# Graph network layer on one core: another order of the tasks of a step on TensorE, ScalarE and VectorE, and four y buffers

## The chip, the cores and the metric

The kernel runs on one core of a Trainium2 chip. The metric is the device time of one execution in microseconds (us), lower is better; the times given are medians over runs.

## What is computed

One layer of message passing over a graph of N = 50000 nodes and E = 25000 edges with H = 128 features, all float32, with a residual and a layer norm at the end. `dst` is sorted. Cut to what matters:

```python
em = concat([x[src], x[dst]], -1)                       # [E, 256]
em = relu(layer_norm(em @ msg_w + msg_b, msg_g, msg_beta)) * edge_weight[:, None]
msgs = segment_sum(em, dst, N)
counts = segment_sum(ones((E, 1)), dst, N)
messages = msgs / (counts + 1e-8) * (counts > 0)
gate = sigmoid(x @ gate_w + gate_b)
combined = concat([x, messages], -1)                    # [N, 256]
h_new = relu(layer_norm(combined @ upd_w + upd_b, upd_g, upd_beta))
new = gate * h_new + (1 - gate) * x
out = plain_layer_norm(x + new)                         # no gain, no bias
```

## The kernel before

The edges stand in 49 groups of 512 (four tiles of 128), the nodes in 98 blocks of 512, two blocks (b = 0 and 1) to each number k from 0 to 48. Every engine runs its own program, and they meet by semaphores. After a head, which handles the first three groups, a walk of steps follows (`walk`, at the top of the kernel; step number `at.c`). In a step each engine calls a list of tasks. `edge(task, at, lag)` calls a task for edge group `at.c - lag` if there is one, `node(task, at, lag, b)` calls it for block b of k = `at.c - lag`. The lists are written out by hand, and their order is the order in which an engine works: an engine never passes a task that waits. All of them are in `step(at)` of each engine; ScalarE has a list of its own, `after_last_edge`, for steps from 49 on.

An edge group g goes through these tasks. GpSimd gathers the rows of x for both ends of the edges (L490, eight indirect DMAs of a tile each, four slots of `pair_rows`). TensorE transposes them into `ps_e` (`src_transposes`, `dst_transposes`, L787), ScalarE copies them to `xsT` and `xdT`. TensorE multiplies by the message weights into `ps_z` (`message`, a bias L780, then L804 and L806). ScalarE squares with a row sum (`z_squares`, L560), then Ln and Exp give `z_rstd`. VectorE scales (`z_norm`, L1115, `zn`), TensorE transposes back into the first half of `ps_e` (`message_transposes`, L813), ScalarE applies gain, shift and relu (`emT_of`, L575), TensorE multiplies by the message half of the update weights (`message_update`, L819, one step later), VectorE scales by the edge weight over the count and adds the target's number as a column (`rows`, L1122 and L1123, `msg_rows`), and SyncE stores them in HBM (`store_rows`, L420).

`src_transposes` waits for emT of the group before, as both use the first half of `ps_e`; `message_update` waits for the same emT.

A block of nodes (k, b) goes through these. SyncE loads x (`load_x`, L383) and a window of stored message rows (`load_window`, L401, two DMAs for a block), which it may do once the rows of group k + 1 are stored. VectorE compares the window's numbers with the block's (`one_hots`, L1130, `onehot`). TensorE transposes x (`x_transposes`, L827), ScalarE copies it (`xT_of`, L581), and TensorE adds x times its weights (L841, with the gate as column 129) and onehot times window (L843) in `ps_u`, in two halves (`first_update`, `other_update`). ScalarE: squares with a row sum in the same halves (`first_squares`, `other_squares`, L586), gate (`gates`, L602), Ln (`u_ln_of`, L607), Exp (`u_rstd_of`, L612), scaling in halves (`first_norms`, `other_norms`, L619, `un`). Each half of an update waits until `un` of the same half of the block before has been read out of `ps_u`. TensorE transposes (`update_transposes`, L858), ScalarE applies gain, shift and relu (`hT_of`, L632), TensorE transposes back (`back_transposes`, L865, `ps_h`), VectorE forms y (`residual`, L1139 and L1144), its statistics (`y_halves`, L1151), a chain of eight small instructions (`sums`, L1161 to L1181), ScalarE Ln and Exp (`y_ln_of` L637, `y_rstd_of` L642), VectorE the output (`result`, L1196), and SyncE stores it (`store_out`, L416).

SyncE's list in a step is: load x of block 1, store out of block 0, store message rows, load x of block 0, store out of block 1, then the windows of both blocks. Since `u_ln`, `u_rstd` and `un` of a block need each other's result, each of them waits for the one before.

```python
def edge(task, at, lag):
    g = at.back(lag)
    if g.inside(HEAD, EG):
        task(g)
def node(task, at, lag, b):
    k = at.back(lag)
    if k.inside(0, NK):
        task(k, b)
```

## Time and profile before

| what | value |
|---|---|
| timed runs, us | 592.34 median of 3 (590.38 to 594.76) |
| span of the profiled execution, first to last instruction, us | 588.6 |
| its own time outside the span | not recorded; the median of the runs stands 3.7 above the span |
| TensorE, matmuls busy, us | 547.6 (93%) |
| TensorE, weight loads busy, us | 522.5 (89%) |
| ScalarE busy, us | 532.3 (90%) |
| VectorE busy, us | 523.8 (89%) |
| GpSimd busy, us | 377.5 (64%) |
| HBM read, written | 75.73 MB, 38.97 MB |

Engines are named PE (matmul), PEld (weight load), DVE (VectorE), ACT (ScalarE), POOL (GpSimd), SP (SyncE). Starts are us from the start of the span. Instructions of one engine overlap a little in this trace, so the distance from one start to the next tells more than the durations. A wait can lie inside that overlap, and then no idle time is shown.

### The profile page before, as it was taken

How to read it: one execution, taken by the hardware profiler on the slowest of the kernel's cores; microseconds unless marked ns; L12 is line 12 of the kernel's file. 1: busy time of each engine (PE TensorE's matmuls, PEld its weight loads, DVE VectorE, ACT ScalarE, POOL GpSimd, SP SyncE). 2: the span in 40 equal slices, each digit the busy share in tenths (PEclk: the TensorE clock that was granted, in tenths of full speed). 3: DMA queues.
4: the chain of work that ended last, by engine and by line, in shares of the span. 5: the costliest groups of instructions: out<-in, count | busy, mean ns of one | idle time of the engine just before them, and what ended most of it. 6: DMA issues, size and time to landing. Idle time of an engine off the chain costs nothing.

```text
span 588.6 us, 17200 instructions
## 1 busy us (share of the span) xinstructions
PE 547.6 (93%) x4636; PEld 522.5 (89%) x4636; DVE 523.8 (89%) x2406; ACT 532.3 (90%) x2504; POOL 377.5 (64%) x396
## 2 busy tenths in 40 slices
PE   3858999999999999999999999999999999999771
PEld 1748999999999999999999999999999999999661
DVE  5962799999999999999999999999999999999987
ACT  0435999999999999999999999999999999999882
POOL 5777777777777777777777777777777767100000
PEclk9997999999999999999999999999999999999996
DMA  4447689889888888798888888888888888756642
GB/s 118 102 93 193 164 206 228 226 205 233 213 211 225 211 220 229 196 234 219 209 233 214 211 234 202 219 232 207 223 220 212 224 212 211 205 142 179 168 122 72
DMA packets 194236, 115.91 MB, mean 197 GB/s; under 512 B 16141, under 2 KB 187606, under 8 KB 194134
## 3 DMA queue, kind: packets, MB, share of 16 engines
q1 hardware_dynamic: 179008, 87.95, 54.8%
q0 software_dynamic: 12544, 25.72, 20.2%
q10 hardware_dynamic: 2582, 1.08, 0.7%
q8 instruction: 40, 0.66, 0.5%
q14 instruction: 62, 0.51, 0.3%
HBM read 75.73 MB, written 38.97 MB: 195 GB/s over the span
## 4 chain that ended last, share of the span: by engine, by line
PE 62%; ACT 23%; DMA 6%; issue 4%; DVE 4%; SPq 1%; DVEq 0%; ACTq 0%
PE ps_u L841 10%; PE ps_u L843 10%; PE ps_z L819 7%; ACT squares L586 5%; PE ps_z L806 5%; PE ps_z L804 5%; PE ps_t L858 5%; PE ps_e L787 5%; ACT un L619 5%; PE ps_x L827 5%; PE ps_h L865 4%; ACT hT L632 3%; PE ps_e L813 3%; DMA window<-rows_scratch 3%; ACT squares L560 3%
## 5 line engine op out<-in xcount | busy, mean ns | idle before, releaser
L490 POOL DMA_INDIRECT pair_rows<-in_x,gather_idx x384 | 369.5, 962 | 120.0 <-issue 114.4
L841 PE MATMUL ps_u<-u_x_gate,xT 128*128 128x129 f32 x760 | 151.1, 281 | 4.5 <-issue 3.7
L843 PE MATMUL ps_u<-window,onehot 128*128 128x128 f32 x760 | 146.6, 274 | 0.0
L841 PEld LDWEIGHTS ps_u<-u_x_gate,xT 128*128 128x128 f32 x760 | 115.1, 191 | 7.9 <-issue 5.7
L843 PEld LDWEIGHTS ps_u<-window,onehot 128*128 128x128 f32 x760 | 115.5, 192 | 0.0
L1196 DVE TENSOR_SCALAR out_rows<-y,y_small,y_rstd 128x128 f32<-128x128 f32 x392 | 109.1, 350 | 2.8 <-ACT y_rstd L642 2.8
L1144 DVE SCALAR_TENSOR_TENSOR y<-ps_h,gate_small,x_rows 128x128 f32<-128x128 f32 x392 | 109.6, 341 | 1.5 <-PE ps_h L865 1.5
L619 ACT ACTIVATE un<-ps_u,u_rstd 128x128 f32<-128x128 f32 x380 | 109.4, 378 | 1.7
L586 ACT ACTIVATE squares<-ps_u 128x128 f32<-128x128 f32 x380 | 106.4, 309 | 3.8 <-PE ps_u L843 3.7
L586 ACT ACTIVATION_READ_ACCUMULATOR squares<-ps_u 128x1 f32 x380 | 89.5, 241 | 0.0
L1151 DVE BATCH_NORM_STATS2 y_stats<-y 128x6 f32<-128x128 f32 x392 | 84.5, 276 | 0.0
L632 ACT ACTIVATE hT<-ps_t,columns 128x512 f32<-128x512 f32 x98 | 78.5, 801 | 0.6
L1130 DVE SCALAR_TENSOR_TENSOR onehot<-window,const_in 128x512 f32<-128x512 f32 x98 | 72.7, 742 | 6.6 <-DMA window<-rows_scratch 6.5
L806 PE MATMUL ps_z<-weights,xdT 128*128 128x128 f32 x392 | 75.8, 275 | 0.0
L804 PE MATMUL ps_z<-weights,xsT 128*128 128x128 f32 x392 | 75.7, 275 | 0.0
L804 PEld LDWEIGHTS ps_z<-weights,xsT 128*128 128x128 f32 x392 | 63.2, 191 | 1.8
L581 ACT COPY xT<-ps_x 128x512 f32<-128x512 f32 x98 | 60.9, 622 | 3.4 <-PE ps_x L827 3.4
L858 PE MATMUL ps_t<-const_in,un 128*128 128x128 f32 x392 | 59.0, 273 | 3.3 <-ACT un L619 3.3
L819 PEld LDWEIGHTS ps_z<-weights,emT 128*128 128x128 f32 x392 | 48.2, 194 | 14.5 <-ACT emT L575 14.5
L819 PE MATMUL ps_z<-weights,emT 128*128 128x128 f32 x392 | 57.6, 291 | 3.0 <-ACT emT L575 2.2
L865 PE MATMUL ps_h<-const_in,hT 128*128 128x128 f32 x392 | 59.3, 274 | 0.9 <-ACT hT L632 0.9
L827 PE MATMUL ps_x<-const_in,x_rows 128*128 128x128 f32 x392 | 59.4, 274 | 0.5 <-DMA x_rows<-in_x 0.5
(141 smaller groups left out, 1042.8 us busy)
## 6 DMA issues: line engine op xcount, KB each, us to landing
x_rows<-in_x SPq DMA_DIRECT2D x98, 256.0 KB
out<-out_rows SPq DMA_DIRECT2D x98, 256.0 KB
window<-rows_scratch SPq DMA_DIRECT2D x196, 112.9 KB
rows_scratch<-msg_rows SPq DMA_DIRECT2D x49, 258.0 KB
pair_rows<-in_x,gather_idx POOLq DMA_INDIRECT x384
const_in<-in_constants ACTq DMA_DIRECT2D x1, 570.0 KB, 8.3
rows_scratch<-pad_rows SPq DMA_DIRECT2D x5, 64.5 KB, 4.2
const_in<-in_constants SPq DMA_DIRECT2D x1, 320.0 KB
```

Source lines behind the costliest of these rows:

```text
L490: return nc.gpsimd.indirect_dma_start(rows[:, j * P:(j + 1) * P], None, x, bass.IndirectOffsetOnAxis(ap=offsets, axis=0))
L586: last = nc.scalar.activation(squares[:, b, j * P:(j + 1) * P], u_tile(k, b, j, P), ACT.Square, accum_out=u_square[b][:, j:j + 1])
L619: last = nc.scalar.activation(un[b][:, j * P:(j + 1) * P], u_tile(k, b, j, P), ACT.Copy, scale=u_rstd[b][:, j:j + 1])
L632: nc.scalar.activation(hT[b][:], ps_t[:], ACT.Relu, bias=columns[:, 3:4], scale=columns[:, 2:3]).then_inc(hT_ready, 1)
L804: nc.tensor.matmul(tile(ps_z, j), tile(xsT[g.c % 2], j), w_src, start=False, stop=False, skip_group_check=True)
L806: last = nc.tensor.matmul(tile(ps_z, j), tile(xdT[g.c % 2], j), w_dst, start=False, stop=True, skip_group_check=True)
L819: last = nc.tensor.matmul(tile(ps_z, j), tile(emT[g.c % 2], j), u_msg, start=True, stop=True)
L827: last = nc.tensor.transpose(tile(ps_x, j), tile(x_rows[slot], j), ident)
L841: nc.tensor.matmul(u_tile(k, b, j, ROW), tile(xT[b], j), u_x_gate[:], start=True, stop=False, skip_group_check=True)
L843: last = nc.tensor.matmul(u_tile(k, b, j, P), tile(onehot[b], j), window[slot][:, j * ROW:j * ROW + P], start=False, stop=True, skip_group ...
L1144: last = v.scalar_tensor_tensor(y[b][:, cols], ps_h[:, cols], gates[:, 1, j:j + 1], x_rows[2 * (k.c % 2) + b][:, cols], ALU.mult, ALU.add)
L1196: last = v.tensor_scalar(out_rows[b][:, cols], y[b][:, cols], y_small[b][:, 5, j:j + 1], y_rstd[b][:, j:j + 1], ALU.subtract, ALU.mult)
```

## The change

The lists of tasks of a step are put in another order on TensorE, ScalarE (both lists) and VectorE. `y` gets four buffers in place of two, indexed by the parity of k and by b. SyncE's and GpSimd's lists, all instructions and all semaphores stay, apart from `xT` of block 0 in the last steps, which is now called in the step in which it is used.

```diff
-        y = [sb(f"y{s}", [P, 512]) for s in range(2)]
+        y = [sb(f"y{s}", [P, 512]) for s in range(4)]
...
             def after_last_edge(at):
+                if at.c > EG:
+                    node(gates, at, 4, 1)
+                if at.c > EG:
+                    node(u_ln_of, at, 4, 1)
+                node(xT_of, at, 3, 0)
                 node(u_rstd_of, at, 4, 1)
-                if at.c == EG:
-                    node(xT_of, at, 3, 0)
                 node(first_norms, at, 4, 1)
                 node(other_norms, at, 4, 1)
+                node(y_ln_of, at, 5, 1)
+                node(y_rstd_of, at, 5, 1)
                 node(first_squares, at, 3, 0)
-                node(y_ln_of, at, 5, 1)
                 node(hT_of, at, 4, 1)
-                node(y_rstd_of, at, 5, 1)
+                node(y_ln_of, at, 4, 0)
                 node(other_squares, at, 3, 0)
+                node(u_ln_of, at, 3, 0)
                 node(xT_of, at, 3, 1)
                 node(gates, at, 3, 0)
-                node(u_ln_of, at, 3, 0)
                 node(u_rstd_of, at, 3, 0)
...
                 node(first_squares, at, 3, 1)
-                node(y_ln_of, at, 4, 0)
+                node(y_rstd_of, at, 4, 0)
                 node(hT_of, at, 3, 0)
-                node(y_rstd_of, at, 4, 0)
                 node(other_squares, at, 3, 1)
-                node(xT_of, at, 2, 0)
-                node(gates, at, 3, 1)
-                node(u_ln_of, at, 3, 1)
...
             def step(at):
+                node(x_transposes, at, 3, 0)
                 node(back_transposes, at, 4, 0)
                 edge(dst_transposes, at, 0)
+                edge(src_transposes, at, 0)
                 edge(message_update, at, 1)
-                edge(src_transposes, at, 0)
...
                 node(other_update, at, 3, 1)
-                node(x_transposes, at, 2, 0)
                 edge(message_transposes, at, 0)
...
-                    last = v.scalar_tensor_tensor(y[b][:, cols], ps_h[:, cols], gates[:, 1, j:j + 1],
-                                                  x_rows[2 * (k.c % 2) + b][:, cols], ALU.mult, ALU.add)
+                    last = v.scalar_tensor_tensor(y[slot][:, cols], ps_h[:, cols], gates[:, 1, j:j + 1],
+                                                  x_rows[slot][:, cols], ALU.mult, ALU.add)
...
                 node(y_halves, at, 4, 1)
+                sums(at, 4, 1)
                 node(one_hots, at, 2, 0)
                 edge(rows, at, 0)
-                sums(at, 4, 1)
                 node(residual, at, 3, 0)
-                node(one_hots, at, 2, 1)
-                node(result, at, 4, 1)
                 node(y_halves, at, 3, 0)
                 sums(at, 3, 0)
+                node(result, at, 4, 1)
+                node(one_hots, at, 2, 1)
```

Of ScalarE's list for the other steps the rows below show the part that the prediction speaks of. The line numbers of the changed kernel are two lower than those of the kernel before. A number behind a name is the buffer.

ScalarE, in the middle of a step of the walk, before: from the second half of squares of block 0 to the squares of the message (`u_ln`, `u_rstd`, `un` are the chain of block 0's norm, `xT1` the copied x of block 1, `gate_exp` the gate).

```order
L586 ACTIVATE squares,u_square0<-ps_u 128x128 x2
L581 COPY xT1<-ps_x 128x512
L602 ACTIVATE gate_exp0<-ps_u,gate_bias 128x4
L607 ACTIVATE u_ln0<-u_square0 128x4
L612 ACTIVATE u_rstd0<-u_ln0 128x4
L619 ACTIVATE un0<-ps_u,u_rstd0 128x128 x4
L560 ACTIVATE squares,z_square<-ps_z 128x128 x4
```

And in the changed kernel:

```order
L586 ACTIVATE squares,u_square0<-ps_u 128x128 x2
L642 ACTIVATE y_rstd1<-y_ln1 128x4
L607 ACTIVATE u_ln0<-u_square0 128x4
L581 COPY xT1<-ps_x 128x512
L612 ACTIVATE u_rstd0<-u_ln0 128x4
L602 ACTIVATE gate_exp0<-ps_u,gate_bias 128x4
L619 ACTIVATE un0<-ps_u,u_rstd0 128x128 x4
L560 ACTIVATE squares,z_square<-ps_z 128x128 x4
```

`u_ln0` moved ahead of `xT1`, and `gate_exp0` behind `u_rstd0`: before, the three instructions of the norm stood directly behind each other, now one of another chain stands between each two. `y_rstd1` moved from ahead of the second half of squares to behind it.

TensorE, from the end of one step to the first update of the next, before (`x_rows` is the x block that is transposed, `zn` the scaled message, `pair_rows` the gathered rows, `emT` the finished message):

```order
L827 MATMUL ps_x<-const_in,x_rows2 128x128 x4
L813 MATMUL ps_e<-const_in,zn1 128x128 x4
L865 MATMUL ps_h<-const_in,hT0 128x128 x4
L787 MATMUL ps_e<-const_in,pair_rows2 128x128 x4
L819 MATMUL ps_z<-weights,emT1 128x128 x4
L787 MATMUL ps_e<-const_in,pair_rows2 128x128 x4
L841 MATMUL ps_u<-u_x_gate,xT0 128x129
```

And in the changed kernel:

```order
L811 MATMUL ps_e<-const_in,zn1 128x128 x4
L825 MATMUL ps_x<-const_in,x_rows2 128x128 x4
L863 MATMUL ps_h<-const_in,hT0 128x128 x4
L785 MATMUL ps_e<-const_in,pair_rows2 128x128 x8
L817 MATMUL ps_z<-weights,emT1 128x128 x4
L839 MATMUL ps_u<-u_x_gate,xT0 128x129
```

The transposes of x moved behind those of the message, and the four source transposes joined the four target ones, ahead of the message update.

VectorE, from the output of block 0 on, before (`y_small` and `gate_small` are the small sums, `onehot0` the comparison for the next block 0):

```order
L1196 TENSOR_SCALAR out_rows0<-y0,y_small0,y_rstd0 128x128 x4
L1151 BN_STATS y_stats1<-y1 128x6 x4
L1130 SCALAR_TENSOR_TENSOR onehot0<-window2,const_in 128x512
L1122 TENSOR_TENSOR msg_rows1<-ps_z,weight_col 128x4x128
L1123 COPY msg_rows1<-dst_col 128x4
L1161 TENSOR_SCALAR gate_small0<-gate_exp0 128x4
L1167 TENSOR_TENSOR y_small1<-y_stats1 128x4
L1168 SCALAR_TENSOR_TENSOR y_small1<-gate_small1,y_stats1 128x4
```

And in the changed kernel:

```order
L1194 TENSOR_SCALAR out_rows0<-y2,y_small0,y_rstd0 128x128 x4
L1149 BN_STATS y_stats1<-y3 128x6 x4
L1159 TENSOR_SCALAR gate_small0<-gate_exp0 128x4
L1165 TENSOR_TENSOR y_small1<-y_stats1 128x4
L1166 SCALAR_TENSOR_TENSOR y_small1<-gate_small1,y_stats1 128x4
L1170 RECIPROCAL gate_small0<-gate_small0 128x4
L1173 SCALAR_TENSOR_TENSOR y_small1<-y_small1 128x4
L1174 TENSOR_TENSOR y_small1<-y_small1,y_stats1 128x4
L1176 SCALAR_TENSOR_TENSOR y_small1<-y_small1,y_stats1 128x4
L1179 TENSOR_TENSOR y_small1<-y_small1 128x4
L1128 SCALAR_TENSOR_TENSOR onehot0<-window2,const_in 128x512
L1120 TENSOR_TENSOR msg_rows1<-ps_z,weight_col 128x4x128
```

The small sums of block 1 moved ahead of `onehot0` and `msg_rows`. The next place on VectorE, before, from the comparison for block 1 on:

```order
L1130 SCALAR_TENSOR_TENSOR onehot1<-window1,const_in 128x512
L1196 TENSOR_SCALAR out_rows1<-y1,y_small1,y_rstd1 128x128 x4
L1151 BN_STATS y_stats0<-y0 128x6 x4
L1161 TENSOR_SCALAR gate_small1<-gate_exp1 128x4
L1167 TENSOR_TENSOR y_small0<-y_stats0 128x4
```

And in the changed kernel, from the end of the sums on:

```order
L1179 TENSOR_TENSOR y_small0<-y_small0 128x4
L1194 TENSOR_SCALAR out_rows1<-y1,y_small1,y_rstd1 128x128 x4
L1128 SCALAR_TENSOR_TENSOR onehot1<-window1,const_in 128x512
L1137 SCALAR_TENSOR_TENSOR gate_small1<-gate_small1 128x4
L1142 SCALAR_TENSOR_TENSOR y3<-ps_h,gate_small1,x_rows3 128x128 x4
```

The output of block 1, `out_rows1`, stood ahead of the statistics of block 0 and now stands behind its sums.

## Rows read from the trace of the kernel before

**Rows 1.** Busy time of each engine in four stretches, 100 to 500 us.
```profile
sum 400.00, PE 398.78 PEld 386.18 DVE 374.65 ACT 396.86 POOL 301.35; mean PE 99.70 PEld 96.54 DVE 93.66 ACT 99.21 POOL 75.34
```

**Rows 2.** Timeline: start, duration, instruction; the first and last message update.
```profile
60.51 1.16 PE L819 MATMUL ps_z<-weights,emT 128*128 128x128 f32 x8
...
546.40 1.16 PE L819 MATMUL ps_z<-weights,emT 128*128 128x128 f32 x8 [0.45 <-ACT emT L575]
```

**Rows 3.** The chain of waits, 300 to 322 us: start, us, what.
```profile
308.79 1.16 PE ps_z L819 x8
...
310.39 0.30 PE ps_u L841 x2
310.69 0.22 PE ps_u L843 x2
...
319.55 1.16 PE ps_z L819 x8
```

**Rows 4.** Who waited for whom, 100 to 500 us: total, times, longest.
```profile
PEld ps_z L819 <- ACT emT L575: 9.4, 37, 0.3
DVE zn L1115 <- ACT z_rstd L570: 8.1, 34, 0.4
DVE onehot L1130 <- DMA window<-rows_scratch: 5.8, 14, 1.1
```

**Rows 5.** Timeline of ScalarE inside a step.
```profile
302.98 0.38 ACT L602 ACTIVATE gate_exp<-ps_u,gate_bias 128x4 f32<-128x4 f32 x1
...
303.14 0.31 ACT L607 ACTIVATE u_ln<-u_square 128x4 f32<-128x4 f32 x1
...
303.48 0.20 ACT L612 ACTIVATE u_rstd<-u_ln 128x4 f32<-128x4 f32 x1
...
303.72 1.14 ACT L619 ACTIVATE un<-ps_u,u_rstd 128x128 f32<-128x128 f32 x4
...
308.62 0.21 ACT L607 ACTIVATE u_ln<-u_square 128x4 f32<-128x4 f32 x1
308.72 0.27 ACT L602 ACTIVATE gate_exp<-ps_u,gate_bias 128x4 f32<-128x4 f32 x1
308.87 0.22 ACT L612 ACTIVATE u_rstd<-u_ln 128x4 f32<-128x4 f32 x1
308.98 0.58 ACT L581 COPY xT<-ps_x 128x512 f32<-128x512 f32 x1
```

**Rows 6.** Timeline of VectorE inside a step.
```profile
299.85 0.16 DVE L1123 COPY msg_rows<-dst_col 128x4 f32<-128x4 f32 x1
...
301.71 0.74 DVE L1130 SCALAR_TENSOR_TENSOR onehot<-window,const_in 128x512 f32<-128x512 f32 x1
...
302.37 1.11 DVE L1196 TENSOR_SCALAR out_rows<-y,y_small,y_rstd 128x128 f32<-128x128 f32 x4
...
303.40 0.86 DVE L1151 BATCH_NORM_STATS2 y_stats<-y 128x6 f32<-128x128 f32 x4
...
304.18 0.33 DVE L1161 TENSOR_SCALAR gate_small<-gate_exp 128x4 f32<-128x4 f32 x1
...
309.14 0.75 DVE L1130 SCALAR_TENSOR_TENSOR onehot<-window,const_in 128x512 f32<-128x512 f32 x1 [0.25 <-DMA window<-rows_scratch]
...
309.99 0.69 DVE L1122 TENSOR_TENSOR msg_rows<-ps_z,weight_col 128x512 f32<-128x512 f32 x1
...
310.60 0.17 DVE L1123 COPY msg_rows<-dst_col 128x4 f32<-128x4 f32 x1
...
311.46 1.12 DVE L1144 SCALAR_TENSOR_TENSOR y<-ps_h,gate_small,x_rows 128x128 f32<-128x128 f32 x4
```

**Rows 7.** Timeline of SyncE's queue in the same step.
```profile
303.51 0.37 SPq L416 DMA_DIRECT2D out<-out_rows  x1
304.15 1.99 SPq L401 DMA_DIRECT2D window<-rows_scratch  x4
```

**Rows 8.** Who VectorE waited for, 526 to 589 us.
```profile
DVE out_rows L1196 <- ACT y_rstd L642: 2.8, 7, 0.5
```

18 lines of the change are left out of this document (9 added, 9 removed).

## The prediction

> **What bounds the kernel now.** I read the page first: three engines are busy for nine tenths of the span each, so no single one stands out. Then the busy time by stage: between 100 and 500 us TensorE's matmuls cover 99.7% of the time, ScalarE 99.2%, VectorE 93.7% [rows 1]. The middle of the kernel is a loop of equal steps, each working on one group of edges and on two blocks of nodes of earlier steps. The message update (L819) comes once in a step: it starts at 60.51 us and for the last time at 546.40 [rows 2], and these are steps 4 and 49, so 45 steps took 485.9 us, 10.80 each. An undisturbed one takes 10.76 (308.79 to 319.55) [rows 3].
>
> Next, what TensorE loses inside a step, in the chain of waits: the eight matmuls of L819 take 1.16 us where two matmuls take 0.22, so 0.89 would do: 0.27 is a wait. The first update after it shows 0.30 for 0.22 [rows 3]. The table of waits names the first: weight loads of L819 waited for emT, 9.4 us in 37 steps of the stage [rows 4]. So TensorE's own work is 10.76 - 0.27 - 0.08 - 0.02 = about 10.38 us in a step.
>
> emT is late because ScalarE is. Its starts show no gap, but two of its small instructions wait for the one before them and the wait lies inside the overlap: u_ln starts 0.34 before u_rstd, u_rstd 0.24 before un [rows 5]. The same two, where other work follows, take 0.10 and 0.11 (308.62 to 308.72, 308.87 to 308.98) [rows 5]. So 0.37 us of every step are dependency waits on ScalarE, and its own work is 10.76 - 0.37 = about 10.39.
>
> The third loop is a memory round: msg_rows are written on VectorE, stored, read back as windows, and compared in onehot, and behind onehot stand the next msg_rows. msg_rows end at 300.01, the window load is issued at 304.15, onehot starts at 309.14 after 0.25 us of waiting for it [rows 6, 7]. Without the wait VectorE would have arrived at 308.89, so it tolerates 8.89 us from msg_rows to the landed window. The table of waits says how often that wasn't enough: 14 of the 37 steps of the stage, 5.8 us, 0.41 each [rows 4].
>
> **The change part by part.** No instruction is added or removed in the steps; only orders and y's buffers differ.
>
> ScalarE's order in a step. xT now stands between u_ln and u_rstd of block 0, and gates between u_rstd and un. This takes away the 0.24 and 0.13 above the 0.10 and 0.11 of covered ones: ScalarE falls from 10.76 to 10.39. What is late next on it: it would reach the second half of squares of block 0 some 0.1 before TensorE has finished that update, which costs nothing while TensorE sets the pace. Splitting un around xsT, and squares around hT, moves as much work as it brings forward; no price between -0.05 and +0.05, I take 0.
>
> TensorE's order. x_transposes goes from the end of a step, before the message transposes, to the head of the next; source transposes now come before the message update, and both wait for emT. Between the message transposes and the first waiter there were two groups of four transposes (0.88 us), now there are three (1.32), so emT has 0.44 us more to be ready. In exchange zn must be ready 0.44 earlier. In the trace zn follows ScalarE: VectorE waited for z_rstd in 34 of the 37 steps, 8.1 us [rows 4]. ScalarE, 0.37 us lighter ahead of the squares of z, is there 0.37 earlier, which leaves 0 to 0.07. With both, TensorE's 0.35 of waits would go, and the step would be 10.38 to 10.45; I take 10.42 for the handovers.
>
> VectorE's order. The small sums of block 1 (0.8 us, from 310.60, a copy included, to 311.46 [rows 6]) move ahead of onehot and msg_rows; result of block 1 moves behind residual, y_stats and sums of block 0. Two consequences. First, onehot loses its slack against the first update: it ended at 309.89 and the update began at 310.39 [rows 3, 6], 0.5 us; now it arrives 0.8 later and the first update stands directly behind it. So each window that lands late delays TensorE in full, where before the half microsecond swallowed it. Second, SyncE's queue: the window loads stand behind the store of out, which waits for result of block 1. After msg_rows stood sums, residual, onehot (0.66) and result; now residual, y_stats (0.78), sums and result [rows 6]. That is 0.12 later, with the handovers 0.2; but the load also waits for the store of msg_rows to land, so in part of the steps nothing moves. I take 0.14 (bounds 0 and 0.22).
>
> Now the memory round in the new order: msg_rows end 1.67 after onehot starts (309.14 to 310.77, with the update's end in it) [rows 6]. At 10.42 a step, the window may take 10.42 - 1.67 - 0.14 = 8.61 us by the old measure. 38% of the steps were beyond 8.89, by 0.41 on average; against 8.61 they are 0.69 over, 0.26 us on the mean of all steps, and those between 8.61 and 8.89 add some 0.04. So 10.42 + 0.30 = 10.72 while gathers run. GpSimd's gathers stop near 500 us and windows then land early; for the last five of the 45 steps I take 10.42. Mean 10.69. Bounds: 10.42 in all (no late window) and 10.76 (nothing gained). Sum: 45 x (10.80 - 10.69) = 4.8 us less, between 17 and 0.
>
> The last steps. Behind the last edge group VectorE has the most work; it stood idle for y_rstd seven times, 2.8 us [rows 8]. The new order for ScalarE brings y_ln and y_rstd of block 1 right behind the sums, and on VectorE result of block 1 has three tasks in between. I take 2.6 of the 2.8 as gone (bounds 0.5 and 3.5, the latter if the onehots' new place shortens the last steps too). The cover: VectorE is then at its own work, about 8.7 us of a step that took 9.6, and TensorE and ScalarE have less.
>
> Four y buffers: same instructions and bytes, other addresses. Result of a block can now stand behind residual of the next one. It costs nothing; without it the new order of VectorE would still be free of overwriting in my reading, so I give it no gain.
>
> Sum: 4.8 + 2.6 = 7.4 us of the profiled execution's span of 588.6, so 581.2. The timed runs have a median of 592.34, 3.7 above that span; carried over, 584.9.
>
> A rule that speaks against it: the rows have ScalarE busy for 99.2% [rows 1]. The Trainium skill ("Perfetto Trace Analysis", section Identifying the Most-Contended Engine) takes occupancy of ScalarE as a fair measure of how near it is to its limit, and for TensorE asks for the weight loads' busy share in place of the matmuls'. By it ScalarE has under 0.1 us of room in a step, and TensorE, at 96.5% of weight loads [rows 1], 0.37. The second agrees with my 0.35; the first would deny the gain, and stands below as the second rival.
>
> **The rivals.**
> 1. The memory round is no limit. For it: over half of the steps had the window in time. Against it: 14 waits with more slack than there will be. Then 45 x 0.38 = 17.1, with 2.6 of the end 19.7: 572.6 us.
> 2. ScalarE has no room: what looks like a wait between u_ln, u_rstd and un is the cost of small instructions wherever they stand. For it: no gap in its row. Against it: 0.10 and 0.11 for the same two in the same step. The step stays 10.8 and only the end gains 2.6: 589.7. The page of the Trainium skill named above, "Perfetto Trace Analysis", would give this.
> 3. Slower: the memory round grows. Result of block 1 needs y_rstd, which ScalarE now computes behind the second half of squares, and that waits for TensorE. Laid end to end from onehot's end, y_rstd is there after 0.1 + 0.89 + 0.44 + 0.89 (two half updates and four transposes) + 0.05 + 0.51 + 0.2 = 3.1 us, and result is due after 0.1 + 0.77 (msg_rows) + 1.03 + 0.78 + 0.78 = 3.5: a room of 0.4, which handovers and a late window can eat. If result waits 0.3 us, out's store and behind it all four window loads go out 0.5 later than now. The round's middle, taken as 8.75 (a little under the 8.89), becomes 9.25; with 1.67 and 0.1 for the spread a step is 11.0: 45 x 0.2 = 9 slower, less 2.6: 598.7. It decides from 0.2 us of such waiting on.
>
> **How the numbers follow.** Forecast 0.45, first rival 0.25, second 0.20, third 0.10. The likeliest: 584.9 us, its own range 580 to 589. For 8 in 10: 573 takes in nearly all of the first rival's full gain, 593 the second rival and some loss. A measurement of this kernel tells about 1% (5.9 us) from no change. Faster by over 1% (under 586.4): 0.7 of the forecast, all of the first rival: 0.57. Slower: the third, 0.10. Within 1%: 0.33.
>
> **What would show it.** The distance of L819's starts: 10.7 with some steps at 10.4 (right), 10.4 throughout (first rival), 10.76 (second). u_ln to u_rstd apart by an xT, with the next starts closing up. emT no longer in the table of waits for TensorE, but onehot or the window's DMA in the chain of waits. Window loads issued about 4.3 us after msg_rows end. No y_rstd waits before result behind 548 us. It would be wrong in its base if TensorE still waited for emT or began to wait for zn, and wrong in the end if VectorE's wait there only changed its name.

## The result, and the profile after

The changed kernel takes 601.75 us (median of 4 runs, 598.28 to 604.09), the kernel before on the same chip 592.74 (4 runs, 590.38 to 594.76). The ratio is 1.0146, 95% interval 1.0103 to 1.0189: slower by about 9 us, where 7.4 us less were forecast.

Its profiled execution took 604.09 us with a span of 602.3, so 1.8 us lie outside. By that, before's span of 588.6 belongs to its run of 590.38, the fastest, and not to the median: of the 3.7 us that the prediction carried over, 1.9 were variation between runs.

In the timeline of TensorE (start, duration, instruction, and the wait ahead of it) stand here the message update that ends TensorE's head, and those of steps 4 and 49:

```profile
51.37 1.86 PE L817 MATMUL ps_z<-weights,emT 128*128 128x128 f32 x7 [0.87 <-ACT emT L575]
65.70 1.06 PE L817 MATMUL ps_z<-weights,emT 128*128 128x128 f32 x8
...
559.62 1.16 PE L817 MATMUL ps_z<-weights,emT 128*128 128x128 f32 x8
```

The last two answer to [rows 2] and cut the span in three: 65.7 us to step 4 (before 60.5), 493.9 for the 45 steps (485.9), 42.7 behind (42.2). The 45 steps hold 8.0 us of the loss: 10.98 us a step instead of 10.80. The first 5.2 are hardly an effect of the new orders: 4.2 are there already at the update that ends the head (51.37, in before 47.14), in work ahead of the walk that the change doesn't touch. Run e15_tail_yrstd below, whose orders are those of the changed kernel up to step 48, reaches step 4 at 61.38, and in the other runs that point lies anywhere from 60.6 to 64.4. So 8.5 us are the change's, which fits the 9.0 between the medians.

Where a step loses time is told by the busy time between 100 and 500 us, then by the table of waits for the same stretch (total, times, longest):

```profile
sum 400.00, PE 389.19 PEld 379.39 DVE 375.48 ACT 391.45 POOL 295.12; mean PE 97.30 PEld 94.85 DVE 93.87 ACT 97.86 POOL 73.78
```

```profile
PEld ps_u L839 <- issue: 17.0, 33, 1.3
DVE msg_rows L1120 <- PE ps_z L817: 17.0, 33, 0.7
...
PE ps_u L839 <- issue: 9.9, 29, 1.2
DVE onehot L1128 <- DMA window<-rows_scratch: 3.1, 4, 1.6
...
DVE zn L1113 <- ACT z_rstd L570: 0.8, 5, 0.2
```

Against [rows 1] TensorE and ScalarE both lost, 2.4 and 1.4 points: a third thing paces them. Against [rows 4], TensorE's wait for emT is gone, as forecast; zn hardly waits for z_rstd any more either, but in a slower step both had more time, so this row doesn't show why. The window's DMA, which was to grow, is named 4 times instead of 14. Two waits come once in nearly every step: TensorE's weight loads stand still before an update, 33 times and 17.0 us (its matmuls 29 times, 9.9 us), and this is new; and VectorE before msg_rows, 33 times and 17.0 us, where before had 24 times and 10.2. "Issue" names nobody, because that wait is for several things. So the two engines must be read side by side. First the chain of waits (start, us, what):

```profile
302.83 0.26 issue
303.08 0.46 PE ps_u L839 x2
303.54 0.22 PE ps_u L841 x2
...
305.54 0.44 PE ps_e L811 x4
...
306.85 0.87 PE ps_e L785 x8
307.72 0.89 PE ps_z L817 x8
```

Then the timeline of VectorE, with TensorE's next update as its last row:

```profile
302.24 0.74 DVE L1128 SCALAR_TENSOR_TENSOR onehot<-window,const_in 128x512 f32<-128x512 f32 x1
...
308.65 0.69 DVE L1120 TENSOR_TENSOR msg_rows<-ps_z,weight_col 128x512 f32<-128x512 f32 x1 [0.50 <-PE ps_z L817]
...
312.13 1.14 DVE L1194 TENSOR_SCALAR out_rows<-y,y_small,y_rstd 128x128 f32<-128x128 f32 x4
313.19 0.74 DVE L1128 SCALAR_TENSOR_TENSOR onehot<-window,const_in 128x512 f32<-128x512 f32 x1
...
314.04 0.46 PE L839 MATMUL ps_u<-u_x_gate,xT 128*128 128x129 f32 x2 [0.32 <-issue]
```

This is a loop. The onehot of block 1, now the last task of VectorE's step, ends at 302.98, and TensorE's update of block 1 starts 0.1 later, after 0.26 of standing still. From there TensorE has a fixed row of work, both halves of the update with the transposes of un between them, transposes of the message, of x, back transposes, eight gathered ones, message update: 303.08 to 308.61, 5.53 us. At 308.65 msg_rows can start, after a wait of 0.50, and VectorE has its own fixed row down to the next onehot of block 1 (msg_rows, y, y_stats, sums, result, onehot): 5.28 us to 313.93. With the two handovers, 10.96 us from update to update (303.08 to 314.04). Neither engine is full, and nothing that they do is late by its own list.

ScalarE's small instructions closed up as the prediction expected (its timeline):

```profile
300.65 0.21 ACT L607 ACTIVATE u_ln<-u_square 128x4 f32<-128x4 f32 x1
300.76 0.57 ACT L581 COPY xT<-ps_x 128x512 f32<-128x512 f32 x1
301.22 0.21 ACT L612 ACTIVATE u_rstd<-u_ln 128x4 f32<-128x4 f32 x1
301.33 0.25 ACT L602 ACTIVATE gate_exp<-ps_u,gate_bias 128x4 f32<-128x4 f32 x1
301.48 1.14 ACT L619 ACTIVATE un<-ps_u,u_rstd 128x128 f32<-128x128 f32 x4
```

Each start follows by the 0.1 to 0.46 that the instruction ahead needs; the 0.34 and 0.24 of [rows 5] are gone. Under the loop this brought the kernel nothing.

### The profile page after: what moved, and what is told of

It is laid out like the page before. It is cut to its first block, busy times and chain, and to the rows that moved or that the text cites. A ratio compares the mean times of both kernels' runs of the same rounds, so it can differ in the third digit from the quotient of the medians.

```text
span 602.3 us, 17200 instructions
## 1 busy us (share of the span) xinstructions
PE 547.7 (91%) x4636; PEld 526.2 (87%) x4636; DVE 532.4 (88%) x2406; ACT 534.4 (89%) x2504; POOL 379.4 (63%) x396
## 4 chain that ended last, share of the span: by engine, by line
PE 79%; DVE 8%; DMA 4%; issue 4%; ACT 3%; POOL 1%; SPq 1%; DVEq 0%; ACTq 0%
PE ps_u L839 14%; PE ps_u L841 12%; PE ps_z L817 7%; PE ps_z L804 7%; PE ps_e L785 7%; PE ps_z L802 7%; PE ps_x L825 6%; PE ps_h L863 6%; PE ps_t L856 6%; PE ps_e L811 3%; DMA x_rows<-in_x 3%; PE ps_z L778 2%; DVE out_rows L1194 2%; DVE y_stats L1149 2%; DVE y L1142 1%
## 5 line engine op out<-in xcount | busy, mean ns | idle before, releaser
L619 ACT ACTIVATE un<-ps_u,u_rstd 128x128 f32<-128x128 f32 x380 | 115.8, 385 | 0.1
L586 ACT ACTIVATE squares<-ps_u 128x128 f32<-128x128 f32 x380 | 103.1, 283 | 13.7 <-PE ps_u L841 11.5
L586 ACT ACTIVATION_READ_ACCUMULATOR squares<-ps_u 128x1 f32 x380 | 79.7, 211 | 0.0
L804 PE MATMUL ps_z<-weights,xdT 128*128 128x128 f32 x392 | 77.5, 280 | 0.0
L802 PE MATMUL ps_z<-weights,xsT 128*128 128x128 f32 x392 | 77.4, 280 | 0.0
L802 PEld LDWEIGHTS ps_z<-weights,xsT 128*128 128x128 f32 x392 | 64.9, 196 | 1.9
L560 ACT ACTIVATE squares<-ps_z 128x128 f32<-128x128 f32 x196 | 52.6, 312 | 11.5 <-PE ps_z L804 11.1
L804 PEld LDWEIGHTS ps_z<-weights,xdT 128*128 128x128 f32 x392 | 61.2, 197 | 0.0
L581 ACT COPY xT<-ps_x 128x512 f32<-128x512 f32 x98 | 56.2, 574 | 3.1 <-PE ps_x L825 3.0
```

The costliest lines, as they stand in the source:

```text
L586: last = nc.scalar.activation(squares[:, b, j * P:(j + 1) * P], u_tile(k, b, j, P), ACT.Square, accum_out=u_square[b][:, j:j + 1])
L619: last = nc.scalar.activation(un[b][:, j * P:(j + 1) * P], u_tile(k, b, j, P), ACT.Copy, scale=u_rstd[b][:, j:j + 1])
L802: nc.tensor.matmul(tile(ps_z, j), tile(xsT[g.c % 2], j), w_src, start=False, stop=False, skip_group_check=True)
L804: last = nc.tensor.matmul(tile(ps_z, j), tile(xdT[g.c % 2], j), w_dst, start=False, stop=True, skip_group_check=True)
```

## The experiments

The length of a step is taken as in the prediction, from starts of the message update: "mean" over the 45 steps, "plain" is the length that comes most often (two numbers: it changes between them). "End" is what lies behind the last one. Each ratio compares with the kernel before, timed beside the run; its medians there lay between 592.0 and 594.9, so the ratios compare better than the times.

| run | built from | us | ratio (95%) | plain | mean | end |
|---|---|---|---|---|---|---|
| kernel before | | 592.74 | | 10.76 | 10.80 | 42.2 |
| changed kernel | | 601.75 | 1.0146 (1.0103 to 1.0189) | 10.92 | 10.98 | 42.7 |
| e1_hot_early | changed | 598.37 | 1.0094 (1.0062 to 1.0126) | 10.68 | 10.90 | 43.8 |
| e2_pe_back | changed | 614.34 | 1.0380 (1.0348 to 1.0413) | 11.23 | 11.23 | 42.6 |
| e3_dve_back | changed | 618.12 | 1.0442 (1.0407 to 1.0477) | 11.30 | 11.25 | 47.7 |
| e4_dve_only | before | 602.26 | 1.0161 (1.0129 to 1.0194) | 10.87/10.93 | 10.93 | 47.0 |
| e5_result_early | changed | 597.39 | 1.0052 (1.0030 to 1.0075) | 10.68 | 10.82 | 47.3 |
| e6_pe_only | before | 597.85 | 1.0049 (1.0016 to 1.0081) | 10.87/10.93 | 10.95 | 42.4 |
| e7_act_only | before | 608.94 | 1.0253 (1.0219 to 1.0288) | 11.19 | 11.19 | 42.2 |
| e8_chain | before | 594.20 | 0.9994 (0.9969 to 1.0020) | 10.74 | 10.79 | 42.3 |
| e9_xhead | before | 591.88 | 0.9972 (0.9947 to 0.9998) | 10.74 | 10.76 | 42.2 |
| e10_xhead_chain | before | 588.47 | 0.9889 (0.9847 to 0.9930) | 10.67 | 10.76 | 42.3 |
| e11_pe_chain | before | 598.40 | 1.0042 (1.0009 to 1.0075) | 10.91 | 10.92 | 42.6 |
| e12_tail_only | before | 600.90 | 1.0114 (1.0041 to 1.0187) | 10.75 | 10.83 | 48.3 |
| e13_hot_late | before | 643.07 | 1.0857 (1.0812 to 1.0902) | 11.80 | 11.78 | 49.3 |
| e14_dve_chain | before | 602.41 | 1.0180 (1.0131 to 1.0229) | 10.75/10.93 | 10.94 | 45.1 |
| e15_tail_yrstd | changed | 598.31 | 1.0096 (1.0058 to 1.0134) | 10.92 | 10.96 | 41.6 |

### Is the loop through onehot of block 1 the cause

Theory A was this loop. Theory B, the memory round of the prediction's third rival, in which result of block 1 holds back the window loads. e1_hot_early takes the onehot out of the loop's end and leaves result where it is:

```diff
                 node(residual, at, 3, 0)
+                node(one_hots, at, 2, 1)
                 node(y_halves, at, 3, 0)
                 sums(at, 3, 0)
                 node(result, at, 4, 1)
-                node(one_hots, at, 2, 1)
```

> The changed kernel with one edit: VectorE makes the onehot of block 1 right behind the residual of block 0, as before, and not last in its step. Theory A (a loop: this onehot ends late, TensorE's first update of block 1 waits for it, all that follows on TensorE up to the message update is late, and VectorE's msg_rows, y, y_stats, sums, result and onehot stand behind that update; 5.4 us on TensorE and 5.5 on VectorE make 10.92): the loop loses y_stats, sums and result, 2.6 us, and no longer sets the step. The step falls from 10.92 to between 10.4 and 10.7 us, TensorE's waits before the first update (27 us in all) fall below 8, and the time is 0.98 to 0.99 of the kernel before. Theory B (the memory round sets the step, since the window loads stand behind result of block 1): result comes 0.66 us later still, so the step stays at 10.9 or grows to 11.2, ratio 1.01 to 1.03. Theory C (ScalarE's new order is at fault): the step stays at 10.92, ratio 1.01 to 1.015.

e5_result_early brings result forward too, and the y_rstd that it needs:

```diff
                 node(residual, at, 3, 0)
+                node(one_hots, at, 2, 1)
+                node(result, at, 4, 1)
                 node(y_halves, at, 3, 0)
                 sums(at, 3, 0)
-                node(result, at, 4, 1)
-                node(one_hots, at, 2, 1)
```

> The changed kernel with VectorE's second half of the step as before (residual of block 0, onehot of block 1, result of block 1, y_stats and sums of block 0) and y_rstd of block 1 ahead of the second half of squares as before; the small sums of block 1 stay ahead of onehot and msg_rows. Theory A+B (two causes: the loop over the onehot of block 1, and the memory round, whose window loads stand behind result of block 1): the onehot is early and the window loads go out 4.2 us after msg_rows end, as before, not 5.1 as with the early onehot alone. The step is 10.4 to 10.7 with few longer ones, mean under 10.75, ratio 0.98 to 0.995. Theory D (the order without the early result and onehot costs more elsewhere, as the kernel with VectorE's old order, 11.25 a step, suggests): the loop from msg_rows over VectorE's tasks to zn and over TensorE to the message update is 7.2 + 3.2 = 10.4 us here, where it is 8.0 + 3.2 = 11.2 with the sums behind msg_rows. If instead the early result and onehot made that kernel slow, this one has 11.2 a step as well, ratio 1.04.

Two successive message updates in e1_hot_early, then the telling row of its table of waits (100 to 500 us):

```profile
390.44 1.06 PE L817 MATMUL ps_z<-weights,emT 128*128 128x128 f32 x8
401.12 1.06 PE L817 MATMUL ps_z<-weights,emT 128*128 128x128 f32 x8
```

```profile
DVE onehot L1128 <- DMA window<-rows_scratch: 7.3, 12, 1.0
```

Plain steps fell from 10.92 to 10.68, below the plain steps of before: the loop paced the changed kernel. But the mean fell only from 10.98 to 10.90, still above the 10.80 of before, since onehot now waited for the window 12 times, 7.3 us, where the loop had hidden all but 4 of such waits. So theory A had the cause of the plain step, and its ratio of 0.98 to 0.99 was missed. The window loads were issued on average 5.13 us after msg_rows here, 4.52 in the changed kernel, 4.23 in before. In e5 they went out after 3.94, the earliest of these, and 8 waits of 6.2 us were still there, with a mean of 10.82. So B is half right: with the loop gone, the memory is next, and how early the loads go out decides a part of it only. The 45 steps of e5 are within 1 us of before's; what its total has lost beside that lies in the last steps (47.3 us for 42.2), which are taken up below.

e13_hot_late is the counter-test: the kernel before, its old orders and four y buffers, with this one task moved to the end of VectorE's step.

```diff
                 node(residual, at, 3, 0)
-                node(one_hots, at, 2, 1)
                 node(result, at, 4, 1)
                 node(y_halves, at, 3, 0)
                 sums(at, 3, 0)
+                node(one_hots, at, 2, 1)
```

> The kernel before with four y buffers and one task moved: VectorE makes the onehot of block 1 last in its step, behind the sums of block 0, and not right behind the residual of block 0. TensorE's, ScalarE's and the rest of VectorE's order stay. Theory A (the loop over this onehot): msg_rows 0.7, sums 0.8, y 1.1, result 1.0, y_stats 0.8, sums 0.8, onehot 0.75 are 5.9 us on VectorE; the first update of block 1 up to the message update 5.2 us on TensorE, its wait for emT with it: 11.0 to 11.3 us a step, TensorE waits before the first update of block 1, ratio 1.025 to 1.045. If this onehot had slack enough, the step stays at 10.76 and the ratio at 1.0.

Its chain of waits, and its timeline of VectorE:

```profile
303.89 0.83 issue
304.73 0.46 PE ps_u L841 x2
```

```profile
303.88 0.75 DVE L1130 SCALAR_TENSOR_TENSOR onehot<-window,const_in 128x512 f32<-128x512 f32 x1
...
310.12 0.69 DVE L1122 TENSOR_TENSOR msg_rows<-ps_z,weight_col 128x512 f32<-128x512 f32 x1 [1.33 <-PE ps_z L819]
...
315.68 0.75 DVE L1130 SCALAR_TENSOR_TENSOR onehot<-window,const_in 128x512 f32<-128x512 f32 x1
```

One task in another place costs 1.04 us a step and 8.6% of the kernel (7 of these 51 us lie in the last steps). Theory A had said 11.0 to 11.3 us a step, so it had the mechanism and too small a size. The four y buffers were never run by themselves, but VectorE's instructions on them are as long here as in before (341 and 343 ns for one of y, 742 and 746 for onehot). The same loop closes: TensorE from 304.73 to just ahead of msg_rows at 310.12, 5.4 us, VectorE from there to the end of the onehot at 316.43, 6.3 (the sums of block 1 lie in it too in the old order, and a wait of result for y_rstd), and 0.1 to the next update. The two onehots stand 11.80 apart. TensorE stands still 0.83 us and VectorE 1.33 in the step.

### Each engine's order alone, and each taken back

The other question was whether one of the three orders carries a gain. e2_pe_back and e3_dve_back are the changed kernel with one engine's old list; e4_dve_only, e6_pe_only and e7_act_only are the kernel before with one new list (e4 with the four y buffers; e7 without `after_last_edge`). The edits are those of the diff of the change.

```diff
@@ e2_pe_back: the changed kernel
-                node(x_transposes, at, 3, 0)
                 node(back_transposes, at, 4, 0)
                 edge(dst_transposes, at, 0)
-                edge(src_transposes, at, 0)
                 edge(message_update, at, 1)
+                edge(src_transposes, at, 0)
...
                 node(other_update, at, 3, 1)
+                node(x_transposes, at, 2, 0)
                 edge(message_transposes, at, 0)
@@ e3_dve_back: the changed kernel
                 node(y_halves, at, 4, 1)
-                sums(at, 4, 1)
                 node(one_hots, at, 2, 0)
                 edge(rows, at, 0)
+                sums(at, 4, 1)
                 node(residual, at, 3, 0)
+                node(one_hots, at, 2, 1)
+                node(result, at, 4, 1)
                 node(y_halves, at, 3, 0)
                 sums(at, 3, 0)
-                node(result, at, 4, 1)
-                node(one_hots, at, 2, 1)
```

> The changed kernel with TensorE's old order. Theory A: between the first update of block 1 and the end of the message update there are four source transposes less, 0.44 us, so the loop is 10.48; with a wait for emT that may come back (0.27) the step is 10.5 to 10.75, ratio 0.99 to 1.0. Theory B: 10.9 as in the changed kernel, the memory round doesn't go over these transposes, ratio 1.01 to 1.015. Theory C: 10.92, the same.

> The changed kernel with VectorE's old order (TensorE's and ScalarE's new ones and four y buffers stay). Theory A: the loop over the onehot of block 1 is gone, step 10.4 to 10.7, ratio 0.98 to 0.99. Theory B: result of block 1 is early again and the window loads too, the same 10.4 to 10.7. Theory C: the step stays at 10.92, ratio 1.01 to 1.015.

> The kernel before with VectorE's new order and four y buffers alone. Theory A: TensorE's old order gives a loop of 10.48 and ScalarE's old order a step of 10.76 of its own, so 10.76 to 10.85 in the middle, and the last steps are up to 1 us longer altogether: ratio 1.0 to 1.01. Theory B: the step is 10.9 or more, ratio 1.01 to 1.02. Theory C: 10.76, ratio 1.0.

> The kernel before with TensorE's new order alone. Loop over zn: msg_rows, sums, y, onehot, result, y_stats, sums, y, zn are 8.0 us on VectorE, and on TensorE message transposes, x transposes, back transposes, eight gather transposes and the message update 3.2 us, 0.88 more than before. So 11.2 to 11.3 us a step, ratio 1.04, with TensorE waiting for zn and VectorE for the message update. If ScalarE's new order were the cause in the kernel with VectorE's old order, this one stays at 10.76, ratio 1.0.

> The kernel before with ScalarE's new order in the steps up to 48 alone. The copy xsT stands between the halves of un, and with TensorE's old order it waits for the source transposes that stand behind the message update: the second half of un, the transposes of un and hT are late. 11.0 to 11.3 us a step, ratio 1.02 to 1.04. If the loss with TensorE's old order came from VectorE's new order, this one is at 10.4 to 10.76, ratio 0.98 to 1.0.

All five are slower than before, and e2 and e3 slower than the changed kernel. Theory A, the loop through onehot alone, had forecast plain steps of 10.5 to 10.75 for e2, 10.4 to 10.7 for e3 and 10.76 to 10.85 for e4, and missed all three: with one order taken out, another circle closes. The orders interlock: none is a gain alone, and the changed kernel gets worse without TensorE's or without VectorE's. ScalarE's alone was not taken back. What closes in e6_pe_only stands in its timeline (VectorE and TensorE):

```profile
304.96 0.69 DVE L1122 TENSOR_TENSOR msg_rows<-ps_z,weight_col 128x512 f32<-128x512 f32 x1 [0.93 <-PE ps_z L819]
...
311.81 0.68 DVE L1115 TENSOR_TENSOR zn<-ps_z,z_rstd 128x512 f32<-128x512 f32 x1
...
312.54 0.66 PE L813 MATMUL ps_e<-const_in,zn 128*128 128x128 f32 x4 [0.30 <-DVE zn L1115]
...
315.88 0.69 DVE L1122 TENSOR_TENSOR msg_rows<-ps_z,weight_col 128x512 f32<-128x512 f32 x1 [0.33 <-PE ps_z L819]
```

Another circle, 10.92 us round (11.2 to 11.3 were expected, with 8.0 for VectorE's part): VectorE from msg_rows to the end of zn, 304.96 to 312.49, 7.5 us with sums of both blocks in it; TensorE from the message transposes to the end of the message update, 3.3. The new TensorE order has lengthened that second part by 0.88 us, as four transposes of x and four of the sources now stand in it. VectorE's new order takes the sums of block 1 (0.8 us) out of the first part, since they now stand ahead of msg_rows: that is what should make TensorE's new order bearable. e3_dve_back lacks it in the same way, and has a stall more, result of block 1 behind a y_rstd that comes late (table of waits):

```profile
PEld ps_e L811 <- DVE zn L1113: 23.2, 36, 0.7
...
DVE out_rows L1194 <- ACT y_rstd L642: 10.5, 35, 0.3
```

And e7_act_only, ScalarE's new list alone:

```profile
DVE out_rows L1196 <- ACT y_rstd L642: 23.9, 35, 0.7
...
ACT xsT L550 <- PE ps_e L787: 12.2, 36, 0.3
```

xsT now stands between the two halves of un and needs the source transposes, which TensorE still makes after the message update; un's second half, and with it the transposes of un, wait behind it. e2_pe_back shows the same wait (12.0 us in 35 steps). And y_rstd of block 1 now stands behind the second squares, while VectorE's old list has result of block 1 early. Which of the two costs how much was not separated.

### Which wait held the kernel before

The prediction took the wait for emT as ScalarE's doing. e8_chain does only ScalarE's chain, e9_xhead only the x transposes, e10_xhead_chain both:

```diff
@@ e8_chain: ScalarE, the kernel before
-                node(xT_of, at, 3, 1)
-                node(gates, at, 3, 0)
                 node(u_ln_of, at, 3, 0)
+                node(xT_of, at, 3, 1)
                 node(u_rstd_of, at, 3, 0)
+                node(gates, at, 3, 0)
@@ e9_xhead: TensorE, the kernel before
+                node(x_transposes, at, 3, 0)
                 node(back_transposes, at, 4, 0)
...
                 node(other_update, at, 3, 1)
-                node(x_transposes, at, 2, 0)
                 edge(message_transposes, at, 0)
```

> The kernel before with one edit of ScalarE's order: u_ln, xT of block 1, u_rstd, gates, un in place of xT, gates, u_ln, u_rstd, un. Theory S (0.37 us of a step are dependency waits on ScalarE, and ScalarE sets the 10.76): the step falls to 10.4 to 10.6, TensorE's wait for emT goes, ratio 0.975 to 0.99. Rival (what looks like a wait is the cost of small instructions wherever they stand): 10.76, ratio 1.0. Rival B (the memory round, 8.8 + 1.6 us on average, takes over): steps of 10.4 with many of 10.8 to 11.5 among them, mean 10.6 to 10.8, ratio 0.985 to 1.0.

> The kernel before with one edit of TensorE's order: the x transposes of block 0 stand at the head of a step in place of before the message transposes; the message update stays ahead of the source transposes. Theory P (TensorE waited for emT because only 0.88 us of work stood between the message transposes and the update, whatever ScalarE did; with 1.32 us the wait goes, and then ScalarE's own 10.76 sets the step): 10.73 to 10.78, no gain, ratio 0.995 to 1.002, TensorE idle in other places. Theory Q (TensorE alone sets the step): 10.4 to 10.5, ratio 0.975 to 0.985.

> The edit of TensorE's order of the run before and the edit of ScalarE's order (u_ln, xT, u_rstd, gates, un) together, all else as in the kernel before. Theory P (two limits of nearly the same size, TensorE with the wait for emT at 10.74 and ScalarE with its dependency waits at 10.76, so that lifting one shows nothing): only both together shorten the step, to 10.4 to 10.55 where the window is in time; with the memory round (8.8 + 1.6 us on average) a mean of 10.5 to 10.7, ratio 0.98 to 0.995. Rival (ScalarE has no room): 10.73 to 10.78, ratio 1.0. Rival (the loop over zn, which must now be ready 0.44 us earlier): 10.6 to 10.9 in all steps, ratio 0.99 to 1.01.

Table of waits of e8_chain, then of e9_xhead:

```profile
PEld ps_z L819 <- ACT emT L575: 8.6, 37, 0.2
```

```profile
PEld ps_e L813 <- DVE zn L1115: 10.7, 37, 0.4
```

Why easing ScalarE alone changes so little stands in the traces of before. The chain of waits has TensorE's transposes of the message, and the timeline has emT of the same step:

```profile
307.47 0.44 PE ps_e L813 x4
```

```profile
307.94 0.80 ACT L575 ACTIVATE emT<-ps_e,columns 128x512 f32<-128x512 f32 x1
```

emT starts 0.03 us behind the end of its transposes (307.91) and ends at 308.74, and the message update starts at 308.79 [rows 3]. So ScalarE was at most 0.03 late for it. TensorE has only eight transposes (0.88 us) in between; the last four start at 308.18, and without a wait the update would have followed 0.44 later, at 308.62, before emT was there.

And of e10_xhead_chain:

```profile
DVE onehot L1130 <- DMA window<-rows_scratch: 13.2, 22, 1.7
...
PEld ps_e L813 <- DVE zn L1115: 0.8, 5, 0.2
```

With ScalarE's chain covered, TensorE still waits for emT in all 37 steps and a step takes 10.74 instead of 10.76. With more time for emT (e9) that wait turns into one for zn, 10.74 again. Only both together take nearly all of both waits away, 10.67, and then the windows are next: 22 waits, 13.2 us, mean 10.76. The 10.4 to 10.55 that were expected of the pair did not come. Its timeline of ScalarE and its chain of waits show two things that are left:

```profile
204.85 0.29 ACT L586 ACTIVATION_READ_ACCUMULATOR squares<-ps_u 128x1 f32 x1
205.17 0.21 ACT L607 ACTIVATE u_ln<-u_square 128x4 f32<-128x4 f32 x1
```

```profile
209.47 0.61 PE ps_e L813 x4
```

With xT no longer ahead of it, u_ln stands directly behind the squares whose sum it needs, and starts 0.32 behind the last of them, where another instruction follows after 0.09. So this edit (in e8, e10, e11 and e14) takes away 0.37 of dependency waits and puts 0.23 back. In the changed kernel y_rstd stands in that place. And TensorE's transposes of zn take 0.61 for 0.44. Which of the two holds the 10.67 was not separated.

e10 is the one version clearly faster than before, 588.47 us, 1.1% by its ratio of 0.9889 (e9, at 0.9972, is so by a hair). Its own profile accounts for only 1.8 us of that (484.1 for 485.9 in the 45 steps). The profiled execution of e10 was one of its slower ones (589.73, where its runs go from 586.22 to 590.08), and that of before its fastest; in part the rest is that. In these profiles e9 and e10 have the same mean, 10.76, so what e10 gains over e9 stands in the plain step and in the timed runs only, and no trace here shows where the rest comes from.

e11_pe_chain (TensorE's whole new order and e8's edit) asks whether ScalarE is what holds e6_pe_only at 10.9, and e14_dve_chain (VectorE's new order, four y buffers and e8's edit) whether it holds e4_dve_only:

> The kernel before with the whole new order of TensorE and the edit of ScalarE's chain. With TensorE's new order alone a step was 10.87 to 10.93. If that was ScalarE (its row was without a gap there), the step falls by about 0.3 to 10.5 to 10.65. If it was the loop msg_rows, VectorE, zn, message transposes, message update, it stays at 10.85 to 10.95.

> VectorE's new order and four y buffers with the edit of ScalarE's chain (u_ln, xT, u_rstd, gates, un), TensorE's order as before. VectorE's new order alone had steps of 10.90 with VectorE waiting for z_rstd. If the loop from the onehot of block 0 over TensorE's updates and message, ScalarE's squares of z and VectorE's zn, result, y_stats and sums back to that onehot set it, ScalarE's earlier arrival at the squares of z shortens it by 0.2 to 0.3: 10.6 to 10.75. If the loop over the onehot of block 1 set it, it stays at 10.85 to 10.95.

Neither got faster. In e11 zn is still waited for (14.8 us in 33 steps), so easing ScalarE's chain doesn't shorten the circle of e6. In e14 the plain step is 10.75 in part of the steps and 10.93 in others, and the mean is that of e4, 10.94: what holds e4 and e14 stays open.

### The last steps

e12_tail_only is the kernel before with ScalarE's new list for the last steps alone; e15_tail_yrstd is the changed kernel with one line of it taken forward:

```diff
@@ e15_tail_yrstd: after_last_edge, the changed kernel
+                node(y_rstd_of, at, 4, 0)
                 node(first_squares, at, 3, 1)
-                node(y_rstd_of, at, 4, 0)
                 node(hT_of, at, 3, 0)
```

> The kernel before with the changed kernel's order of ScalarE for the steps from 49 on alone. Theory T (the new list puts y_rstd of block 0 behind the first squares of block 1, which wait for TensorE, which waits for the onehot of block 1): with VectorE's old order this onehot is early, so the last steps take 9.3 to 9.8 each, and the time from the last message update to the end stays within 1 us of the 42.2 before: ratio 0.998 to 1.002. If the list alone were good as forecast, 39 to 40 us, ratio 0.995. If it is bad by itself, 43.5 or more.

> The changed kernel with y_rstd of block 0 ahead of the first squares of block 1 in ScalarE's list for the steps from 49 on. The middle stays at 10.92 a step. Theory T (in the last steps result of block 0 waits 0.9 us, three times, since y_rstd stands behind squares that wait for TensorE and the late onehot): from the last message update to the end 42.7 falls to 39.5 to 41.5, ratio to the kernel before 1.008 to 1.013. If something else held the end, 42.5 or more.

VectorE in the last steps of the changed kernel, result of block 0 in the first and the last of three successive steps:

```profile
568.13 1.12 DVE L1194 TENSOR_SCALAR out_rows<-y,y_small,y_rstd 128x128 f32<-128x128 f32 x4 [0.96 <-ACT y_rstd L642]
...
587.79 1.11 DVE L1194 TENSOR_SCALAR out_rows<-y,y_small,y_rstd 128x128 f32<-128x128 f32 x4 [0.91 <-ACT y_rstd L642]
```

Steps of 9.83 us (19.66 for two), each with a wait of 0.9. y_rstd of block 0 stands behind the first squares of block 1; these wait for TensorE's update, and that for the late onehot. In e15 the wait of result for y_rstd is gone from the table and the end takes 41.6 us instead of 42.7, just short of the 39.5 to 41.5 expected. e12 has 48.3, where 43.5 or more was to mean that the list is bad by itself. Its table of waits (540 to 600 us) tells why:

```profile
ACT y_ln L637 <- DVE y_small L1179: 11.4, 6, 3.2
DVE out_rows L1194 <- ACT y_rstd L642: 9.1, 4, 3.3
```

y_ln of block 0 is early in the new list, and VectorE's old order has its sums late: ScalarE stands still up to 3.2 us, with the xT behind it that TensorE needs. So the last steps interlock too. ScalarE's new list with VectorE's old second half of a step takes 47.3 to 48.3 (e3, e5, e12), VectorE's new order with ScalarE's old list 45.1 and 47.0 (e14, e4), both new 41.6 to 43.8, both old 42.2 to 42.6 (e13 aside).

## Why the prediction was wrong

It gave 584.9, a range of 573 to 593, and slower a chance of 0.10; it came out at 601.75. By its steps:

- **The base.** Right: 485.9 us in 45 steps. Two limits at 10.38 and 10.39 were named. No run came near them: the shortest plain step of any version is 10.67. In e10 a wait of 0.17 for zn is left on TensorE and one of 0.23 ahead of u_ln on ScalarE. In e1 and e5 zn and the onehot of block 0 still follow each other through TensorE and ScalarE without much idle time, which I read as the next loop; no run took it apart.
- **ScalarE's order.** "emT is late because ScalarE is" was wrong: emT started 0.03 behind its transposes, and the wait came from TensorE's own order as much. The 0.37 us of dependency waits went away in the rows as forecast, but no run shows a gain of that size: the chain alone is worth 0.02 us a step (e8 against before), and on top of TensorE's edit 0.07 (e10 against e9). The whole new list alone costs 0.4 us a step (e7), by xsT behind the source transposes and y_rstd behind the squares; in the changed kernel neither wait stands in the table, so the 0 for splitting un was not refuted.
- **TensorE's order.** Its pieces were right: emT's wait went, zn had to be 0.44 earlier. ScalarE's shorter chain made zn early enough where only the x transposes had moved (e10). With the source transposes ahead of the message update as well it did not (e11: 14.8 us of waits): the circle of e6 was the longer one, and what shortens that is VectorE's moving the sums of block 1 ahead.
- **VectorE's order: the step that failed.** "Two consequences" spoke of the onehot of block 0 and of SyncE's queue. Of the onehot of block 1, which moves behind statistics, sums and result, some 2.6 us of VectorE, nothing was said: its waiter, TensorE's update of block 1, was not looked up. Adding up rows of before would have shown it: 5.3 us of TensorE from that update to the end of the message update (0.22 for two matmuls and 0.44 for four transposes, as in the chains of waits), 5.25 of VectorE from msg_rows to that onehot [rows 6], 10.55 in a circle and so over the 10.42 that was claimed. The two handovers (0.15) and the longer first pair behind the stop (0.24) make it the 10.9 that was measured, over the 10.76 of before. Taking this onehot out of the loop's end (e1) brought the plain step down to 10.68, and moving it there in the kernel before (e13) cost 1.04 us a step.
- **The memory round.** The issue was forecast at about 4.3 us after msg_rows and came at 4.52. Its price was hidden under the loop here (4 waits) and came out where the loop was gone (e1, e5) and in e10, where a step is shorter. Two slips in the working changed little: 309.14 to 310.77 is 1.63 us, not 1.67, and 45 steps of 0.11 are 5.0 us, not 4.8.
- **The last steps.** 39.6 us forecast, 42.7 measured. The 2.6 were to come from waits for y_rstd that go; with the other order they came back at block 0, 0.9 us in a step, since its y_rstd moved behind squares that wait for TensorE. e15 recovers 1.1.
- **The four y buffers.** The remark that the new order would be free of overwriting with two was a reading of mine; it fits the new list, where result of block 1 still stands ahead of the next residual of block 1. The order with two buffers was not run.
- **The rivals.** The first, 572.6, and the second, 589.7, fell. But the second's price for ScalarE's chain, nothing, is nearer to the 0.02 of e8 than my 0.37. The third, 598.7, had the sign and nearly the size, but by luck, for the mechanism was another: not a result that waits for y_rstd and sends windows late, but an onehot that TensorE waits for.
- **The occupancy of ScalarE.** In before, ScalarE is busy for 99.2% of the stretch [rows 1], which leaves 0.8% of 10.76, or 0.09 us a step. Easing its chain gave 0.02 alone (e8) and 0.09 together with TensorE's edit (e10). The 0.37 read out of the same row was shown by no run. The Trainium skill ("Perfetto Trace Analysis", section Identifying the Most-Contended Engine) takes occupancy of ScalarE as a fair measure of nearness to its limit. The shortest steps measured here agree with that; they don't settle it, as other waits were left in them.

## What to carry to other kernels

Where engines keep fixed lists and meet by semaphores, price a moved task by the circles that it closes: from the task to its first waiter, along that engine's list to what releases the first engine again, and back down its list to the task. Do this for every moved task and for each of its copies (block 0 and block 1), since the one that was left out cost 1.04 us a step in e13. Two waits of equal size hide each other: lifting one shows nothing, and only the pair tells what either is worth.

## What was unexpected of the hardware

- **A stop on TensorE costs more than the idle time that is shown for it.** Here is the stop of the loop above, in the timeline of the changed kernel:

```profile
302.23 0.60 PE L863 MATMUL ps_h<-const_in,hT 128*128 128x128 f32 x4
303.08 0.46 PE L839 MATMUL ps_u<-u_x_gate,xT 128*128 128x129 f32 x2 [0.26 <-issue]
303.38 0.39 PE L841 MATMUL ps_u<-window,onehot 128*128 128x128 f32 x2
```

In a running row, four transposes take 0.44 us from start to start and a pair of matmuls 0.22, so these two pairs would have started at 302.67 and 302.89. They start 0.41 and 0.49 late, with 0.26 shown as idle. A stop has to be priced by starts; by that this one costs 0.23 more than its idle time.

- **The head varies between executions.** Between 40 and 60 us TensorE's granted clock was 0.83 on average in before and 0.66 in the changed kernel, on about the same busy time and fewer matmul records (112 and 87). These are the windows of before, then of after; behind the counts stand the clock, the DMA share and GB/s:

```profile
40.00:60.00 20.00, 16.05 (x112) 15.23 (x113) 4.44 (x7) 10.69 (x50) 15.12 (x17) 0.83 0.70 181
```

```profile
40.00:60.00 20.00, 15.98 (x87) 15.05 (x86) 4.27 (x12) 7.20 (x28) 15.12 (x17) 0.66 0.60 149
```

From the third message update to the fourth it took 12.6 to 16.6 us over the runs here (13.4 in before, 14.3 in the changed kernel). A single span of this kernel is read only behind that point.
